# A four-part chain on one core: own values grouped by four heads in paged attention, state-space functions at other heads

## The diff under test

The probabilities of the own keys of four heads are now gathered into one 128-column block when they are scaled, turned once, multiplied on VectorE with a 0/1 row pattern into a block-diagonal 128 x 512 tile, and multiplied once, with 512 columns, by the own values of four heads, which lie on 128 partitions. The output of four units shares one bank and is copied out at once. Own values are stored to DRAM by head, in four transfers for each of one. SyncE reads page numbers ahead of its wait; GpSimd loads the next queries in the second half. In project_out the functions stand at heads 1, 4, 6, 8, 9 and 12 of 14 peeled ones, and four small loads of the next stage are issued at its start. Left out of the diff are the counts of the stores' semaphores, two views with new names for the same tile, and the lines of the next stage from which the small loads are taken.

```diff
@@ -140,7 +140,7 @@
 
         m.q_dram = scratch("q_dram", [B, D, HQ * S])
         m.k_dram = scratch("k_dram", [2, B, D, HALF * S])
-        m.v_dram = scratch("v_dram", [2, TOK, HALF * D])
+        m.v_dram = scratch("v_dram", [2, B, HALF, S, D])
         m.lag_dram = scratch("lag_dram", [S, L + P])
 
 
@@ -163,7 +163,8 @@
 
         gathered = ctx.enter_context(ExitStack())
         m.kg = gathered.enter_context(nc.sbuf_tensor("gathered_keys", [P, 2, NPP + 1, HALF, S], F32, side="right"))
-        m.vg = gathered.enter_context(nc.sbuf_tensor("gathered_values", [P, 2, KT + 1, HALF, D], F32, side="right"))
+        m.vg = gathered.enter_context(nc.sbuf_tensor("gathered_values", [P, 2, KT * HALF * D + D], F32, side="right"))
+        m.own_p = gathered.enter_context(nc.sbuf_tensor("own_probs_blocks", [P, 2, HALF * P], F32, side="right"))
         m.k_in = [m.sem("k_in0"), m.sem("k_in1")]
         m.own_k_in = [m.sem("own_k_in0"), m.sem("own_k_in1")]
         m.v_in = [m.sem("v_in0"), m.sem("v_in1")]
@@ -230,16 +231,25 @@
     pool.wait_ge(m.rows_ready, hb + 1)
 
 
+def value_block(m, half, k):
+    return m.vg[:, half, k * HALF * D:(k + 1) * HALF * D]
+
+
+def own_value_block(m, half):
+
+    return m.vg[:, half, KT * HALF * D:KT * HALF * D + D]
+
+
 def gather_block(pool, t, m, half, k):
 
-    pool.indirect_dma_start(out=m.vg[:, half, k, :, :].rearrange("p h d -> p (h d)"), out_offset=None,
+    pool.indirect_dma_start(out=value_block(m, half, k), out_offset=None,
                             in_=t["v"].rearrange("a g k n -> (a g k) n"),
                             in_offset=bass.IndirectOffsetOnAxis(ap=m.idx_now[:, half, k:k + 1], axis=0)).then_inc(m.v_in[half], 16)
 
 
 def load_own_values(pool, m, n, half):
-    pool.dma_start(m.vg[0:S, half, KT, :, :].rearrange("p h d -> p (h d)"),
-                   m.v_dram[half, bass.ds(n * S, S), :]).then_inc(m.v_in[half], 16)
+    pool.dma_start(own_value_block(m, half),
+                   m.v_dram[half, bass.ds(n, 1), :, :, :].rearrange("o h s d -> (o h s) d")).then_inc(m.v_in[half], 16)
 
 
 def gather_values(nc, pool, t, m, hb, n, half):
...
@@ -358,7 +368,9 @@
                     sp.wait_ge(w_low_ready, KT * (c - 1))
                     load_weights(c, c % 2)
                 sp.wait_ge(released, u + 1 + LEAD)
-                sp.dma_start(m.v_dram[u // TILES, (u % TILES) * P:(u % TILES + 1) * P, :], stage_v[:, u % RING, :]).then_inc(v_out[u % RING], 16)
+                for b in range(BPT):
+                    sp.dma_start(m.v_dram[u // TILES, (u % TILES) * BPT + b, :, :, :].rearrange("h s d -> s h d"),
+                                 stage_v[b * S:(b + 1) * S, u % RING, :].rearrange("s (h d) -> s h d", h=HALF)).then_inc(v_out[u % RING], 16)
 
             def iteration(it, keys):
                 for i in range(PAIR):
@@ -376,7 +388,7 @@
                 iteration(it, False)
             iteration(ITERS, True)
             for i in range(RING):
-                sp.wait_ge(v_out[i], 16 + 16 * VU // RING)
+                sp.wait_ge(v_out[i], 16 * BPT * (1 + VU // RING))
 
         @block.gpsimd
         def _(pool):
...
@@ -647,16 +659,21 @@
 def attend_pages(nc, t, m):
 
     sem = m.sem
-    kg, vg, k_in, v_in, q_in = m.kg, m.vg, m.k_in, m.v_in, m.q_in
+    kg, k_in, v_in, q_in = m.kg, m.k_in, m.v_in, m.q_in
     q_t = m.qb[:, :].rearrange("p (s h n) -> p s h n", s=2, h=HK)
     tiles = m.wk[:, 0:8 * LA].rearrange("p (s n) -> p s n", s=8)
     mask, masked, probs = tiles[:, 0:2], tiles[:, 2:4], tiles[:, 4:8]
-    probs_t = m.wk[:, 8 * LA:].rearrange("p (s n) -> p s n", s=2)
+    probs_t = m.wk[:, 8 * LA:8 * LA + 2 * L].rearrange("p (s n) -> p s n", s=2)
+    own = m.wk[:, 8 * LA + 2 * L:8 * LA + 2 * L + 2 * P].rearrange("p (s n) -> p s n", s=2)
+    own_t = m.own_p
     out_t = m.big[:, :].rearrange("p (h n) -> p h n", h=HQ)
     row_max, bias, row_sum, inv_sum = (m.small[:, 128 + 4 * i:132 + 4 * i] for i in range(4))
+    own_rows = m.small[:, 144:144 + HALF]
     UNITS = B * HK
     PER = 16
     ITERS = UNITS // PER
+    GROUPS = UNITS // HALF
+    GPI = PER // HALF
 
     vector_order = sem("vector_order2")
     scored = sem("scored")
@@ -668,6 +685,9 @@
     p_turned = sem("p_turned")
     p_copied = sem("p_copied")
     summed = sem("summed")
+    own_turned = sem("own_turned")
+    own_spread = sem("own_spread")
+    group_summed = sem("group_summed")
     stored = sem("stored")
     K_DMAS, V_DMAS = 16 * NPP, 16 * (KT + 1)
 
@@ -677,6 +697,15 @@
 
         o = (j % 2) * 1024 + 512 - FIRST * PSIZE
         return m.psum[:, o:o + LA]
+
+    def turned_bank():
+        return bank(m, 4)
+
+    def own_bank():
+        return bank(m, 5)[:, 0:P]
+
+    def out_bank(g):
+        return bank(m, 6 + g % 2)
 
     with nc.Block() as block:
         @block.sync
@@ -686,9 +715,9 @@
             def keys(n):
 
                 for half in range(2):
-                    sp.wait_ge(scored, (2 * n + half) * HALF - HALF + LEAD)
                     if half == 0:
                         pages = page_numbers(sp, m, regs, n)
+                    sp.wait_ge(scored, (2 * n + half) * HALF - HALF + LEAD)
                     load_pages(sp, t, m, pages, half)
 
             with sp.Fori(1, B) as n:
@@ -703,25 +732,26 @@
             for done in m.q_out:
                 pool.wait_ge(done, m.q_out_all)
 
-            def batch(n, slot, with_queries):
-
-                if with_queries:
-                    pool.wait_ge(scored, n * HK - HK + LEAD)
-                    load_queries(pool, m, n, slot)
+            def batch(n, next_slot):
+
                 for half in range(2):
                     pool.wait_ge(scored, (2 * n + half) * HALF - HALF + LEAD)
                     load_own_keys(pool, m, n, half)
-                    pool.wait_ge(summed, (2 * n + half) * HALF - HALF + LEAD)
+                    if half == 1 and next_slot is not None:
+                        load_queries(pool, m, n + 1, next_slot)
+                    pool.wait_ge(group_summed, 2 * n + half - 1 + LEAD)
                     gather_values(nc, pool, t, m, 2 * n + half, n, half)
 
-            batch(1, 1, False)
-            with pool.Fori(1, ITERS) as it:
-                batch(2 * it, 0, True)
-                batch(2 * it + 1, 1, True)
+            batch(1, 0)
+            with pool.Fori(1, ITERS - 1) as it:
+                batch(2 * it, 1)
+                batch(2 * it + 1, 0)
+            batch(B - 2, 1)
+            batch(B - 1, None)
 
         @block.tensor
         def _(pe):
-            for s in (scored, p_turned, summed):
+            for s in (scored, p_turned, summed, own_turned, group_summed):
                 pe.sem_inc(s, LEAD)
 
             def scores(it, j):
@@ -741,28 +771,40 @@
                 pe.wait_ge(normed, u + 1 + LEAD)
                 pe.wait_ge(p_copied, u + LEAD)
                 for k in range(KT):
-                    nc.tensor.transpose(bank(m, 4)[:, k * P:(k + 1) * P], probs[:, j % 4, k * P:(k + 1) * P], m.ident)
-                nc.tensor.transpose(bank(m, 5)[0:S, 0:P], probs[:, j % 4, L:LA], m.ident).then_inc(p_turned, 1)
+                    ins = nc.tensor.transpose(turned_bank()[:, k * P:(k + 1) * P], probs[:, j % 4, k * P:(k + 1) * P], m.ident)
+                ins.then_inc(p_turned, 1)
+
+            def turn_own(g, i):
+                pe.wait_ge(own_spread, g + LEAD)
+                nc.tensor.transpose(own_bank(), own[:, i % 2, :], m.ident).then_inc(own_turned, 1)
 
             def output(it, u, j):
-                slot, h = (j // HALF) % 2, j % HALF
-                if j % HALF == 0:
+                slot, r = (j // HALF) % 2, j % HALF
+                if r == 0:
                     pe.wait_ge(v_in[slot], (2 * it + j // HK) * V_DMAS + V_DMAS)
+                    pe.wait_ge(stored, GPI * it + j // HALF + 1 - 2 + LEAD)
                 pe.wait_ge(p_copied, u + 1 + LEAD)
-                pe.wait_ge(stored, u + 1 - 2 + LEAD)
                 for k in range(KT):
-                    nc.tensor.matmul(bank(m, 6 + j % 2)[:, 0:P], vg[:, slot, k, h, :], probs_t[:, j % 2, k * P:(k + 1) * P],
-                                     start=(k == 0), stop=False)
-                nc.tensor.matmul(bank(m, 6 + j % 2)[:, 0:P], vg[0:S, slot, KT, h, :], probs_t[0:S, j % 2, L:L + P],
-                                 start=False, stop=True).then_inc(summed, 1)
+                    ins = nc.tensor.matmul(out_bank(j // HALF)[:, r * P:(r + 1) * P], value_block(m, slot, k)[:, r * D:(r + 1) * D],
+                                           probs_t[:, j % 2, k * P:(k + 1) * P], start=(r == 0 and k == 0), stop=False, skip_group_check=True)
+                ins.then_inc(summed, 1)
+
+            def output_own(g, i):
+                pe.wait_ge(own_spread, g + 1 + LEAD)
+                nc.tensor.matmul(out_bank(i), own_value_block(m, i % 2), own_t[:, i % 2, :], start=False, stop=True,
+                                 skip_group_check=True).then_inc(group_summed, 1)
 
```

(108 more changed lines are left out.)

## The computation

```python
kc = k_cache[block_table].reshape(bsz, L, HK, D)      # L = 512, HK = 8
vc = v_cache[block_table].reshape(bsz, L, HK, D)
k_all = jnp.concatenate([kc, k], axis=1)              # 512 cached + 32 own
v_all = jnp.concatenate([vc, v], axis=1)
k_all, v_all = jnp.repeat(k_all, 4, axis=2), jnp.repeat(v_all, 4, axis=2)
scores = jnp.einsum('bqhd,bkhd->bhqk', q, k_all) * SCALE
scores = jnp.where(valid[:, None, None, :], scores, -1e+30)
probs = jax.nn.softmax(scores, axis=-1)
o = jnp.einsum('bhqk,bkhd->bqhd', probs, v_all).reshape(bsz, seqlen, HQ * D)
out = jnp.einsum('bse,de->bsd', o, Wo)
...
dt = jnp.exp(log_dt)                                  # state-space lag kernel
A = -jnp.exp(log_A_real) + 1j * A_imag
dtA = A * dt[:, None]
P = dtA[:, :, None] * jnp.arange(length, dtype=jnp.float32)
Cs = Cc * (jnp.exp(dtA) - 1.0) / A
K = 2.0 * jnp.einsum('hn,hnl->hl', Cs, jnp.exp(P)).real
```

## Baseline

| what | value |
|---|---|
| median of 3 runs | 1586.29 us (1585.19 to 1590.25) |
| the profiled execution's own time | 1577.99 us |
| its span | 1576.3 us, granted clock 0.982 |
| PE busy | 1483.9 us (94%) |
| DVE busy | 868.8 us (55%) |
| ACT busy | 860.0 us (55%) |
| POOL busy | 723.9 us (46%) |

### One profiled run, no edit

One profiled execution on the slowest core, in us unless ns is written; L12 is line 12 of the kernel. 1 busy time (PEld: TensorE's weight loads), 2 busy tenths in 40 slices (PEclk: granted clock), 3 DMA queues, 4 the chain that ended last, 5 costly groups with the idle time before them and its releaser, 6 DMA issues. The chain is left out here.

```text
span 1576.3 us, 32670 instructions
## 1 busy us (share of the span) xinstructions
PE 1483.9 (94%) x8848; PEld 1205.6 (76%) x8848; DVE 868.8 (55%) x2263; ACT 860.0 (55%) x2593; POOL 723.9 (46%) x938
## 2 busy tenths in 40 slices
PE   6999999989999999999999999998879997898789
PEld 4878888868888888888888888887658884555486
DVE  3678887755455555555545545554850007888527
ACT  3589898855555555555555555555322224666412
POOL 2187777844444455445445444543456641222011
PEclk9999999999999999999999999999989999999899
DMA  7443434457677776767776776774111150000341
GB/s 194 147 135 107 140 110 130 132 145 205 199 212 204 216 207 201 225 198 202 226 200 194 225 209 195 221 202 121 43 34 53 47 200 3 0 0 0 106 155 53
DMA packets 239288, 228.38 MB, mean 145 GB/s; under 512 B 28208, under 2 KB 200400, under 8 KB 237456
## 3 DMA queue, kind: packets, MB, share of 16 engines
q1 hardware_dynamic: 209168, 134.69, 29.7%
q0 software_dynamic: 30080, 93.21, 19.7%
HBM read 200.45 MB, written 27.34 MB: 145 GB/s over the span
## 5 line engine op out<-in xcount | busy, mean ns | idle before, releaser
L801 DVE CUSTOM_DVE_ANT_0 wk<-psum,wk 128x544 f32<-128x544 f32 x256 | 185.4, 724 | 356.7 <-PE psum L738 356.7
L829 ACT ACTIVATE wk<-psum 128x512 f32<-128x512 f32 x256 | 152.9, 597 | 347.6 <-PE psum L745 338.2
L235 POOL DMA_INDIRECT gathered_values<-in_v,idx_now x256 | 263.8, 1030 | 111.1 <-issue 59.6
L754 PE MATMUL psum<-wk,gathered_values 128*128 128x128 f32 x2048 | 270.8, 275 | 2.2 <-ACT wk L830 1.7
L754 PEld LDWEIGHTS psum<-wk,gathered_values 128*128 128x128 f32 x2048 | 248.8, 192 | 6.0 <-ACT wk L830 2.2
L405 POOL TENSOR_SCALAR roped<-raw,wk 128x128 f32<-128x128 f32 x320 | 186.5, 601 | 118.1 <-DVE raw L579 116.5
L737 PE MATMUL psum<-gathered_keys,qb 128*128 128x288 f32 x512 | 193.3, 459 | 7.6 <-DMA gathered_keys<-in_kT 4.5
L823 ACT ACTIVATE wk<-wk,small 128x544 f32<-128x544 f32 x256 | 187.5, 732 | 3.3 <-DVE small L805 3.3
L611 PE MATMUL psum<-w_high,x_high 128*128 128x512 f32 x384 | 159.0, 414 | 14.3 <-DVE w_low L526 10.9
L744 PE MATMUL psum<-ident,wk 128*128 128x128 f32 x1024 | 153.8, 273 | 0.9 <-DVE wk L787 0.9
L738 PE MATMUL psum<-gathered_keys,qb 128*128 128x256 f32 x512 | 153.1, 381 | 0.0
(11 more groups left out here) (252 smaller groups left out, 2671.5 us busy)
## 6 DMA issues: line engine op xcount, KB each, us to landing
gathered_keys<-in_kT SPq DMA_DIRECT2D x1024, 64.0 KB
q_dram<-stage_q SPq DMA_DIRECT2D x64, 256.0 KB, 2.3
qb<-q_dram POOLq DMA_DIRECT2D x32, 512.0 KB
gathered_values<-in_w SPq DMA_DIRECT2D x11, 1024.0 KB, 5.4
wo_raw<-in_wo SPq DMA_DIRECT2D x32, 256.0 KB, 2.7
big<-lag_dram SPq DMA_DIRECT2D x32, 256.0 KB, 5.2
v_dram<-stage_v SPq DMA_DIRECT2D x16, 256.0 KB, 3.0
k_dram<-stage_q SPq DMA_DIRECT2D x16, 256.0 KB, 2.3
```

Source lines behind the costliest of these rows:

```text
L235: pool.indirect_dma_start(out=m.vg[:, half, k, :, :].rearrange("p h d -> p (h d)"), out_offset=None, in_=t["v"].rearrange("a g k n -> (a g ...
L754: nc.tensor.matmul(bank(m, 6 + j % 2)[:, 0:P], vg[:, slot, k, h, :], probs_t[:, j % 2, k * P:(k + 1) * P], start=(k == 0), stop=False)
L801: nc.vector.tensor_tensor_reduce(out=masked[:, j % 2, :], in0=scores_bank(j), in1=mask[:, j // HK, :], scale=1.0, scalar=-3.0e38, op0=ALU. ...
L829: nc.scalar.activation(probs_t[:, j % 2, 0:L], bank(m, 4), ACT.Copy)
```

## On the chip

Change in run time: -5.7%.

The changed kernel takes 1495.28 us (median of 4 runs, 1490.79 to 1500.5) against 1585.94 us before (4 runs): ratio 0.9429, 95% interval 0.9401 to 0.9458, faster by about 91 us.

The account below looks back on a forecast made before the run. The prediction took TensorE to bound the attention stage, at 2.97 us a unit. From 1586.3 us it took off 62 (attention stage), 23 (output projection) and 1 (stores and constant loads), giving 1500 us, range 1481 to 1528.

Parts of the forecast that it names:

- 62 us in the attention stage: Attention stage: 69 us over 256 shorter units, less what late key landings may return, taken as 62 us gained.
- TensorE bounds the attention stage: Attention stage: a unit, one key head of one batch item, repeats every 2.97 us on TensorE with hardly a gap.
- A unit falls from 2.97 to 2.70 us: Attention stage: own-value product and extra transpose done once per four units save 0.27 us a unit, 69 us over 256.
- Late keys take 7 of 69 us: Attention stage: keys come next as the limit; late landings may return part of the 69 us, leaving 62 us.
- Reading the page numbers ahead gives something back: SyncE's key queue, attention stage: reading page numbers ahead of the wait gives back some issue room; no separate size.
- 23 us from the output projection: Output projection: functions spread over fourteen heads find arguments ready; about 17 us idle and some 6 us lost clock go.
- 1 us from earlier constants and smaller stores: Outside the two main stages: extra value stores and earlier constant loads together taken as 1 us gained.
- The risk named, key pages and own-value rows at 12.5 us a half: Attention stage: these set the pace, half a batch taking 12.5 instead of 11.9 us, giving 1599 us; chance of slower 0.02.

## Review

### Why the prediction was right in its sum and wrong in its terms

The forecast was 1500 us, from 62 us in the attention stage, 23 in the output projection and 1 elsewhere; 1495.28 us was measured. The cause of the gain, with the numbers that show it: the product of the 32 own values on a tile of 32 rows held TensorE up in each of 256 units (one key head of one batch item each), and, once that was gone, the old places of the query load and of the reading of page numbers made keys late. The kernel before, with only that product padded to 128 rows of zeros, was 37 us faster (ratio 0.9766); with only these two moved as in the change, 13 us (0.992); with both, and no grouping, 71 us (0.9552), more than the two apart, and its attention stage lasted 704.3 us, against 705.2 in the changed kernel and 775.3 before. The state-space functions of the output projection moved to other heads, alone, gave 16 us (0.9898). The product of 0.9552 and 0.9898 is 0.9455, inside the interval of the changed kernel, 0.9401 to 0.9458.

- **TensorE bounds the attention stage.** Right for the kernel before: busy 596.4 of 600 us. No longer so in the changed kernel, where half as many key-page loads take 55 us off the stage.
- **A unit falls from 2.97 to 2.70 us.** This term was mis-sized: it fell to 2.50. The prediction counted the product on 32 rows from its own first weight load, 0.41 us, and left out what it did to the value products ahead of it: it counted their 1.09 us as unchanged. Padded to 128 rows, the same product took 0.22 us and the value products ahead of it 0.89: the price of the small tile was 0.39 us a unit, half of it in front of the product. That half, 0.20 us, is what the forecast fall of 0.27 us lacked of the measured 0.47. The cost of the new product held: 0.86 us for four heads. The Trainium skill, TensorEngine Tiling, Key Properties, says that a change of the tiling mode drains TensorE; the 0.20 us in front and the 0.20 us behind agree with it, while the transpose on 128 rows and 32 columns in the same unit, another change of the tile, shows no such price (0.12 us from its load to the next). The Trainium skill, TensorE: Matmul & The Clock Gate, Why this matters for your kernels, has a single product with K = 32 take the time of one with K = 128; for one that stands between products of 128 rows the measurement differs, 0.61 us with what it adds in front against 0.22, and decides.
- **Late keys take 7 of 69 us.** Also mis-sized, and the other way: of 256 x 0.47 = 120 us of TensorE's work that went, the stage kept 70; the trace has 44 us of waits for key pages where it had 4. That 62 us were forecast and 70.1 measured is luck: the two errors hid each other.
- **Reading the page numbers ahead gives something back.** This step failed for the change as it stands. With the numbers behind the wait again the kernel took 1492.16 us (ratio 0.9405), no more than the 1495.28 of the changed one: they are read ahead of a first half, and the queue had 3.2 us to spare there already in the kernel before. The prediction had no term for the place of the query load, and that one counts: put back alone it cost 23 us (ratio 0.9575), and together with the late page numbers 74 us (0.9897). The orders of the loads suggest that both then delay the keys of the same half, which was not timed. TensorE waits up to 3.7 us there; behind one wait of 2.48 us its clock falls to 0.50, and it is 0.93 on average in 400 to 1000 us.
- **23 us from the output projection.** Right in kind, too large: 14 us in the traces and 16 by the ratio with nothing else changed. The forecast had 17 us of idle time and 6 us of lost clock go; 12.3 us of idle time and 1.4 us of busy time went. About 3.6 us of the idle time that it counted lay ahead of the stage's first weight load, a wait of 4 to 5 us for split operands stays with the functions in their new places, and the clock stays at 0.97 and 0.93 in two stretches.
- **1 us from earlier constants and smaller stores.** Nothing of it is seen: the part ahead of the attention stage is 2.0 us longer and the part behind the projection 0.6 us, and the former differs by up to 6.2 us between traces of kernels in which it is the same code.
- **The risk named, key pages and own-value rows at 12.5 us a half.** It did not come: a half batch item takes 11.0 us (705.2 / 64). With the query load and the page numbers back in their old places it takes 786.6 / 64 = 12.3 us, with waits for key pages of 76 us; that own-value rows have a part in this is not shown.

One thing stays open: with the query load and the page numbers in their old places, the grouped kernel is slower in this stage (786.6 us) than the padded one (736.4), though TensorE has less work in it. It has longer waits (76 us against 50) and the lower clock (0.93 against 0.99); whether the own values in 128 short rows have a part in making its keys later was not tried.

### What to carry to other kernels

When TensorE bounds a stage, look at the distance between starts ahead of an odd-shaped product as well as behind it: a few products on 32 rows among many on 128 cost more than their columns, and padding with zero rows may be all that is needed. When a bound is shortened, find what will be late next, and which big transfer is in flight beside it; the place of one 512 KB load of queries was worth 23 us here with the page numbers read ahead, and about 78 us (ratio 0.9897 against 0.9405) with them read late. And undo parts together as well as one by one: put back one at a time the reading of page numbers cost nothing and the query load 23 us, together 74.

### What the runs showed of the hardware that was not expected

A float32 product with 32 rows between products with 128 cost 0.39 us more than one padded with zeros to 128 rows, while a transpose with 128 rows and 32 columns between full ones showed no such price: in the kernel padded to 128 rows its weight load starts 0.54 us after the first of the four ahead of it, and the next follows 0.12 us later. After a wait of 2.48 us TensorE was granted 0.50 of its clock for about 3 us, after one of 1.66 us it kept 1.00. And the key pages' time depended more on the number of issues and packets than on bytes: half the issues, with half the packets and bytes, took 55 us off the stage, half the bytes in as many issues and packets 18 us, by one run of each.
